# Attention mask added by TensorE, earlier bo and weight splits, activation read from PSUM, and all copies of transposed probabilities on ScalarE

### What does this kernel compute?

```python
x = max(f + (-div(A f) + 0.5 * curvature(B f)) * dt, 0)          # 16 x 512 x 512
# transformer layer, 16 batches, S = D = 512, 16 heads of 32, FF 2048
scale, shift = split(silu(sin_emb(timestep)) @ W_ada + b_ada)
x = ln(x) * (1 + scale) + shift
q, k, v = (x @ Wq + bq), (x @ Wk + bk), (x @ Wv + bv)
scores = (q / sqrt(32)) @ k.T + attention_bias                   # 16 x 16 x 512 x 512
scores = where(src_mask, -inf, scores)
ctx = softmax(scores) @ v
x = x + (ctx @ Wo + bo)
h = ln(x) * g2 + beta2
y = h @ W1 + b1
x = x + (y * sigmoid(1.702 * y)) @ W2 + b2
# adapter of the batch's domain, layer norm, rotation of quadruples by theta and phi
h = gelu(x @ down_W.T + down_b); h = h @ expert_W[d].T + expert_b[d] + emb[d]
x = ln(h @ up_W.T + up_b + x) * gamma + beta
out = rotate(x, theta, phi)
```

### What does the change do?

The mask is no longer added to the bias by POOL; TensorE adds it to each score block in PSUM, as a bf16 product of an identity (`mask_eye`) and the mask rows. DVE's score step then waits for the bias DMA itself. POOL adds `bo` to `xin` at the start of a batch's attention instead of after its third group. ACT makes the high part of the weights at the start of each of the first three groups instead of in their third step. The activation of the feed-forward stage reads PSUM and adds `b1` itself, and DVE's widening step is gone. DVE makes none of the copies of transposed probabilities, ACT all of them.

```diff
--- before.py
+++ after.py
@@ -50,7 +50,6 @@
 F_ITEM = (5, 2, 1, 0)
 S_LEAD, EXP_LEAD = 7, 6
 ENTRIES = 17 * 4
-DVE_TURN = 3
 CTX_PARTS = ((2, 5), (2, 10), (3, 6))
 START = 4
 ROOTS = 12
@@ -435,6 +434,7 @@
         scale_row, shift_row = sb("scale_row", [P, D]), sb("shift_row", [P, D])
         mask8, mask_add = sb("mask8", [P, TB, S], U8), sb("mask_add", [P, TB, S], BF16)
         sel_T = sb("sel_T", [A, A])
+        mask_eye = sb("mask_eye", [P, P], BF16)
         cur = sb("cur", [P, 8])
         xin = sb("xin", [P, TB, D])
         tok = sb("tok", [P, TB, D])
@@ -476,12 +476,12 @@
         proj_full, proj_read = [sem(f"proj_full{s}") for s in range(2)], [sem(f"proj_read{s}") for s in range(2)]
         v_copied = sem("v_copied")
         qk_hi, qk_lo = sem("qk_hi"), sem("qk_lo")
-        bias_masked, score_full, scored, exped, inv_ready, inverted = (
-            sem(n) for n in ("bias_masked", "score_full", "scored", "exped", "inv_ready", "inverted"))
+        eye_ready, score_full, scored, exped, inv_ready, inverted = (
+            sem(n) for n in ("eye_ready", "score_full", "scored", "exped", "inv_ready", "inverted"))
         probT_full, pv_done, ctx_scaled = (sem(n) for n in ("probT_full", "pv_done", "ctx_scaled"))
         turned_copied = [sem(f"turned_copied{u}") for u in range(2)]
         ctx_hi, ctx_lo = sem("ctx_hi"), sem("ctx_lo")
-        z2_ready, res_biased, geled, g_hi, g_lo, ff2_done = (sem(n) for n in ("z2_ready", "res_biased", "geled", "g_hi", "g_lo", "ff2_done"))
+        z2_ready, res_biased, g_hi, g_lo, ff2_done = (sem(n) for n in ("z2_ready", "res_biased", "g_hi", "g_lo", "ff2_done"))
         y_ready, y_biased, hid_wide, hid_ready, mixed, out_ready = (sem(n) for n in ("y_ready", "y_biased", "hid_wide", "hid_ready", "mixed", "out_ready"))
 
         rows_of = lambda t, b: t[b:b + 1].rearrange("o (t p) c -> p (o t) c", p=P)
@@ -504,7 +504,7 @@
             @block.sync
             def _(sp):
                 for signal in (*w_hi, *w_lo, *proj_full, *proj_read, probT_full, tok_ready, mask_ready, mixed, ff2_done,
-                               pv_done, g_lo, turn_lo, scored, *turned_copied, ctx_scaled, bias_masked, out_ready):
+                               pv_done, g_lo, turn_lo, scored, *turned_copied, ctx_scaled, out_ready):
                     sp.sem_inc(signal, START)
                 sp.sem_inc(out_done, 16)
                 for signal in stack_in:
@@ -631,18 +631,8 @@
                     pool.wait_ge(var_ready, count)
                     pool.tensor_tensor(rstd[:, q:q + 1], var[:, q:q + 1], minus_half[:, q:q + 1], ALU.pow).then_inc(rstd_ready, 1)
 
-                def add_mask(b, g, q, halves=(0, 1)):
-                    for h in halves:
-                        pool.wait_ge(bias_in[q][h], 16 * (4 * b + g + 1))
-                        half = prob[:, HG * q + 2 * h:HG * q + 2 * h + 2, :]
-                        pool.tensor_tensor(half, half, mask_add[:, q:q + 1, :].to_broadcast([P, 2, S]), ALU.add).then_inc(bias_masked, 1)
-
-                def group(b, g):
-
-                    split_lo(0, ITEMS[0] * b + W0_QK + g + 2)
-                    for q in range(TB):
-                        add_mask(b, g + 1, q)
-
+                pool.wait_ge(keep["ident_in"], 16)
+                pool.tensor_copy(mask_eye[:], ident[:]).then_inc(eye_ready, 1)
                 for q in range(TB):
                     root(q + 1, q)
                 split_lo(2, W2_QK0)
@@ -650,18 +640,16 @@
                 split_lo(1, W1_V)
                 split_lo(0, W0_QK + 1)
 
-                pool.wait_ge(mask_ready, 1 + START)
-                for q in range(TB):
-                    add_mask(0, 0, q)
                 pool.wait_ge(consts_in, 16 * 12)
                 for b in range(0, B):
 
                     more = b + 1 < B
-                    for g in range(G - 1):
-                        group(b, g)
-                    split_lo(1, ITEMS[1] * b + W1_O)
+                    split_lo(0, ITEMS[0] * b + W0_QK + 2)
                     pool.wait_ge(turn_full, TURNS * b + KB)
                     pool.tensor_tensor(xin[:], xin[:], bcast(row["bo"]), ALU.add).then_inc(xin_biased, 1)
+                    for g in (1, 2):
+                        split_lo(0, ITEMS[0] * b + W0_QK + g + 2)
+                    split_lo(1, ITEMS[1] * b + W1_O)
                     for c in range(2):
                         split_lo(*chunk_item(b, 0, c))
                     for q in range(TB):
@@ -675,12 +663,8 @@
                     pool.tensor_tensor(res[:], res[:], bcast(row["b2"]), ALU.add).then_inc(res_biased, 1)
                     split_lo(*chunk_item(b, 1, 1))
 
-                    if more:
-                        pool.wait_ge(mask_ready, b + 2 + START)
                     for f in range(6, NF):
                         split_lo(*chunk_item(b, f // 4, f % 4))
-                        if more and f >= 8:
-                            add_mask(b + 1, 0, (f - 8) // 2, (f % 2,))
                         if more and f < 6 + TB:
                             root(ROOTS * b + 2 * TB + f - 5, f - 6)
                     if more:
@@ -715,6 +699,10 @@
 
                 def group(b, g):
                     first, last = g == 0, g == G - 1
+                    if not last:
+
+                        act.wait_ge(proj_full[1], FILLS * b + FILL_QK + g + 2 + START)
+                        split_hi(0, ITEMS[0] * b + W0_QK + g + 2)
                     for i in range(16):
                         if i + EXP_LEAD < 16:
                             exp(b, g, i + EXP_LEAD)
@@ -723,12 +711,11 @@
 
                                 act.wait_ge(inverted, G * b + g)
                             exp(b, g + 1, i + EXP_LEAD - 16)
-                        if i % 4 != DVE_TURN:
-                            e = entry(g, i)
-                            act.wait_ge(probT_full, ENTRIES * b + e + 1 + START)
-
-                            act.wait_ge(pv_done, 64 * b + max(16 * g + i // 4 * 4 - 4, 0) + START)
-                            act.activation(probT[:, i % 8, :], turned[e % 2][:], ACT.Copy).then_inc(turned_copied[e % 2], 1)
+                        e = entry(g, i)
+                        act.wait_ge(probT_full, ENTRIES * b + e + 1 + START)
+
+                        act.wait_ge(pv_done, 64 * b + max(16 * g + i // 4 * 4 - 4, 0) + START)
+                        act.activation(probT[:, i % 8, :], turned[e % 2][:], ACT.Copy).then_inc(turned_copied[e % 2], 1)
                         if i == 14:
                             e = scale_entry(g)
                             act.wait_ge(probT_full, ENTRIES * b + e + 1 + START)
@@ -740,10 +727,6 @@
                             q_hi(b, g + 1, i, FILL_QK + g + 1)
                         if i == 4 and last:
                             split_hi(1, ITEMS[1] * b + W1_O)
-                        if i == 2 and not last:
-
-                            act.wait_ge(proj_full[1], FILLS * b + FILL_QK + g + 2 + START)
-                            split_hi(0, ITEMS[0] * b + W0_QK + g + 2)
 
                 def q_hi(b, g, c, fill):
                     if c == 0:
@@ -820,11 +803,11 @@
 
                     def chunk(i, c, last):
                         f, s = 4 * i + c, c % 2
+                        act.wait_ge(proj_full[s], FILLS * b + FILL_F + 2 * i + c // 2 + 1 + START)
+
+                        act.wait_ge(g_lo, NF * b + f - 1 + START)
+                        act.activation(gel[:, s, :], proj[s][:], ACT.Gelu_apprx_sigmoid, bias=col["b1"][:, f:f + 1]).then_inc(proj_read[s], 1)
                         act.wait_ge(proj_read[s], FILLS * b + FILL_F + 2 * i + c // 2 + 1 + START)
-
-                        act.wait_ge(g_lo, NF * b + f - 1 + START)
-                        act.activation(gel[:, s, :], wide[:, s, :], ACT.Gelu_apprx_sigmoid).then_inc(geled, 1)
-                        act.wait_ge(geled, NF * b + f + 1)
 
                         act.wait_ge(ff2_done, NF * b + f - 1 + START)
                         act.activation(parts[:, 2 * s, :], gel[:, s, :], ACT.Copy).then_inc(g_hi, 1)
@@ -928,8 +911,8 @@
                     t.wait_ge(scored, (m - 1 if g or i >= 2 else 64 * b) + START)
                     if q == 0:
                         t.wait_ge(stack_in[j], 64 * (4 * b + g + 1) + 64)
-                    t.matmul(score[i % 2][:], stack[g % 2][:, j, 0, q * P:(q + 1) * P], stack[g % 2][:, j, 1, :], start=True, stop=True) \
-                        .then_inc(score_full, 1)
+                    t.matmul(score[i % 2][:], stack[g % 2][:, j, 0, q * P:(q + 1) * P], stack[g % 2][:, j, 1, :], start=True, stop=False)
+                    t.matmul(score[i % 2][:], mask_eye[:], mask_add[:, q, :], start=False, stop=True).then_inc(score_full, 1)
 
                 def await_turned(b, e):
 
@@ -985,10 +968,12 @@
                         if i % 4 == 1 and not (first and i == 1):
                             pv(b, *((g, i // 4 - 1) if i > 1 else (g - 1, TB - 1)))
 
+                t.wait_ge(eye_ready, 1)
```

(18 more changed lines are left out.)

### What did one profiled run look like?

One profiled execution on the slowest core, in us unless ns is written; L12 is line 12 of the kernel. 1 busy time (PEld: TensorE's weight loads), 2 busy tenths in 40 slices (PEclk: granted clock), 3 DMA queues, 4 the chain that ended last, 5 costly groups with the idle time before them and its releaser, 6 DMA issues.

```text
span 5072.0 us, 69560 instructions
## 1 busy us (share of the span) xinstructions
PE 4190.8 (83%) x24784; PEld 3047.7 (60%) x24784; DVE 3288.4 (65%) x6295; ACT 2343.1 (46%) x4444; POOL 2431.2 (48%) x1148
## 2 busy tenths in 40 slices
PE   7995788887888888888888888887889788888887
PEld 3431566665666566666666666665666565666665
DVE  8981656566665756576666766666766757665764
ACT  0012544546363645546363645545363635445362
POOL 0000564545556464545556464645455554645453
PEclk9995899999989999998999899999989899999999
DMA  3323744536353645435353635545363636445351
GB/s 118 111 92 79 203 147 122 173 97 184 104 175 127 192 127 146 152 110 171 105 175 119 187 123 143 159 116 170 104 182 109 187 127 169 145 119 163 103 168 50
DMA packets 534757, 704.22 MB, mean 139 GB/s; under 512 B 45280, under 2 KB 254992, under 8 KB 534384
## 3 DMA queue, kind: packets, MB, share of 16 engines
q1 hardware_dynamic: 517520, 666.23, 44.5%
q10 hardware_dynamic: 16896, 33.56, 1.8%
HBM read 529.30 MB, written 35.72 MB: 111 GB/s over the span
## 4 chain that ended last, share of the span: by engine, by line
PE 36%; DVE 20%; ACT 10%; issue 7%; POOL 6%; SPq 5%; DMA 5%; ACTq 0%; DVEq 0%; POOLq 0%
PE bank L862 22%; SPq L536 5%; PE bank L907 5%; PE bank L943 3%; DVE parts L1225 3%; PE bank L966 3%; POOL prob L638 2%; POOL w L627 2%; PE bank L931 2%; DVE prob L1133 2%; DVE xin L1095 2%; DMA prob<-in_fside_Bx16xSxS 2%; ACT prob L713 2%; DVE xin L1081 2%; DVE wide L1221 2%
## 5 line engine op out<-in xcount | busy, mean ns | idle before, releaser
L638 POOL TENSOR_TENSOR prob<-prob,mask_add 128x1024 f32<-128x1024 f32 x512 | 1150.5, 2272 | 430.1 <-DMA prob<-in_fside_Bx16xSxS 429.8
L627 POOL TENSOR_TENSOR w<-w_raw,w 128x1024 fp32r<-128x1024 f32 x240 | 605.4, 2522 | 762.0 <-ACT w L704 633.3
L713 ACT ACTIVATE prob<-prob,low 128x512 f32<-128x512 f32 x1024 | 732.7, 717 | 347.4 <-DVE low L1133 346.2
L943 PE MATMUL bank<-ident,prob 128*128 128x128 f32 x4096 | 677.5, 293 | 199.7 <-ACT probT L731 188.3
L943 PEld LDWEIGHTS bank<-ident,prob 128*128 128x128 f32 x4096 | 520.8, 151 | 372.4 <-ACT prob L713 255.7
L1133 DVE CUSTOM_DVE_ANT_0 prob<-bank,prob 128x512 f32<-128x512 f32 x1024 | 695.2, 680 | 0.5 <-issue 0.5
L627 POOL TENSOR_TENSOR stack<-V,stack 128x1024 fp32r<-128x1024 f32 x144 | 356.4, 2476 | 561.6 <-ACT stack L704 561.4
L931 PE MATMUL bank<-stack 128*128 128x512 f32 x1024 | 493.2, 484 | 102.2 <-DMA stack<-parts 55.2
L731 ACT ACTIVATE probT<-bank 128x512 f32<-128x512 f32 x768 | 449.6, 587 | 258.1 <-PE bank L943 257.6
L907 PE MATMUL bank<-xT,w 128*128 128x512 f32 x1152 | 423.6, 472 | 136.6 <-POOL w L627 136.6
L826 ACT ACTIVATE gel<-wide 128x512 f32<-128x512 f32 x256 | 161.9, 632 | 786.3 <-DVE wide L1221 786.3
(11 more groups left out here) (182 smaller groups left out, 6578.7 us busy)
## 6 DMA issues: line engine op xcount, KB each, us to landing
prob<-in_fside_Bx16xSxS SPq DMA_DIRECT2D x512, 512.0 KB, 5.1
stack<-parts SPq DMA_DIRECT2D x1024, 128.0 KB, 2.4
V<-in_L_cond_W SPq DMA_DIRECT2D x256, 256.0 KB, 3.9
w_raw<-in_L_cond_W SPq DMA_DIRECT2D x256, 256.0 KB, 3.0
field<-in_x SPq DMA_DIRECT2D x16, 1024.0 KB, 5.4
x<-total ACTq DMA_DIRECT2D x16, 1024.0 KB, 6.0
xin<-x SPq DMA_DIRECT2D x16, 1024.0 KB, 5.6
w_raw<-in_L_cond_Wv SPq DMA_DIRECT2D x64, 256.0 KB, 2.8
```

The source lines that it names most:

```text
L627: pool.tensor_tensor(w[s][:, 1, :], w_raw[s], w[s][:, 0, :].bitcast(F32), ALU.subtract).then_inc(w_lo[s], 1)
L638: pool.tensor_tensor(half, half, mask_add[:, q:q + 1, :].to_broadcast([P, 2, S]), ALU.add).then_inc(bias_masked, 1)
L713: act.activation(prob[:, i, :], prob[:, i, :], ACT.Exp, bias=low[:, i:i + 1], scale=-1.0, accum_out=total[:, g % 2, i:i + 1]).then_inc(exp ...
L943: mm = t.transpose(turned[e % 2][:, k * P:(k + 1) * P], prob[:, i, k * P:(k + 1) * P], ident[:])
```

### How long did it take before?

| | before |
|---|---|
| median of 3 runs | 5038.13 us (5034.03 to 5039.47) |
| the profiled execution's own time | 5074.56 us |
| span of its trace | 5072.0 us |
| mean granted TensorE clock | 0.921 |
| TensorE (PE) busy | 4190.8 us, 83% of the span |
| VectorE (DVE) busy | 3288.4 us, 65% |
| ScalarE (ACT) busy | 2343.1 us, 46% |
| GpSimd (POOL) busy | 2431.2 us, 48% |

### What happened to the run time?

Change in run time: -0.44%.

| | before | after |
|---|---|---|
| median | 5038.13 us (5032.97 to 5039.47, 5 runs) | 5013.89 us (5010.14 to 5020.92, 5 runs) |
| ratio to before, 95% interval | | 0.9956 (0.994 to 0.9973) |
| the profiled execution's own time | 5074.56 us | 5020.92 us |
| mean granted TensorE clock | 0.921 | 0.933 |
| POOL busy | 2431.2 us | 1272.0 us |

The change saves 24 us, 0.5%, or 1.5 us a batch.

The account below looks back on a forecast made before the run. TensorE and its inputs were taken to bound the kernel. Gains of 14.5 us a batch against costs of 7, 5 and 1 gave -1.5 us a batch, -24 us in all: 5014 us, range 4925 to 5120.

Parts of the forecast that it names:

- The early split: Weight split at the group's start on ACT: ACT stands some 5 us in group two, less in three; cost 5 us a batch.
- The feed-forward stage: Feed-forward stretch: 7.46 us without TensorE, 4.5 of it waiting for low parts; no widening or POOL mask adds returns 7 us.
- The bo add: Late in attention: a 5.01 us DVE context step beside POOL's bo add precedes a TensorE gap; early bo returns 4 us.
- the products: 64 mask products a batch on TensorE in attention, up to 16 us, counted as a 7 us cost because of gaps.
- the chain: Mask add between bias DMA and score step (2.15 us) leaves the chain: gain of 2 us a batch.
- other low parts: Less POOL traffic beside the low parts outside the feed-forward term: gain of 1.5 us a batch, by judgement.
- ACT's further copies: ACT's 16 more copies a batch, 0.59 us each, fall mostly into idle time: cost of 1 us a batch.

### Why the forecast time was met although its steps were not

The forecast was 5014 us, as a sum of about -1.5 us a batch. The measured time is 5013.89 us. It was met by luck: two errors of the same size cancelled.

**The main cause of the measured outcome.** The early weight split costs nearly all that the rest of the change gains. With the split alone put back into the third step of each group the kernel took 4812.56 us: the split costs 201 us, 12.6 us a batch, and the rest of the change gains 226 us, 14.1 us a batch. The difference is the measured 24 us. The prediction had the same two sides at 5 and 6.5 us.

**The early split, forecast as a cost of 5 us a batch, cost 12.6.** The prediction said that ACT would stand some 5 us at the start of the second group and less at that of the third. ACT stood 6.07 and 5.62 us for the weight's DMA in the batch read, and TensorE was idle for 4.69 and 4.23 us behind it. With the late split ACT waited 2.5 and 0.7 us in the whole run, instead of 86.3 and 82.6 us. The new place could not be free: the sync queue issues this weight only behind the last bias transfer of the group before, at 2550.50, when ACT already stood waiting, and ACT could start at 2556.25.

The step that failed is what the prediction made of this. It argued that TensorE would wait for that weight in any case. That holds in part for the second group, which got 3.0 us shorter with the late split; in the kernel before TensorE had waited 2.38 us for that weight. It does not hold for the third, whose new weight, for the output projection, nobody needs until attention is over: 5.2 us. The first group was 4.0 us shorter, and there the cause is another. The early split also brings POOL's low part, and behind it the bo add, forward, so that this add of 4.53 us stands beside a low part on DVE, which took 4.75 us; with the late split all 128 such low parts took 0.69 us at most. ACT's stall also holds up the sync queue, which began the 16 transfers of the next query and key parts 5.4 us later; TensorE waited for these only 1.1 us a batch more.

**The clock, not in the sum.** The two levels of TensorE's clock are 1.2 and 2.4 GHz; a mean of 0.933 over 5018.9 us is 673 us at the lower, one of 0.957 over 4806.6 us is 413 us. After the 2.85 us gap in the first group a score product took 0.79 us, against 0.48 us just before the gap. The difference of 260 us is 16 us a batch at half rate, worth at most 8 of the 12.6 us. How much of it is the clock alone was not separated. The Trainium skill, TensorE: Matmul & The Clock Gate, Part 1, says that the throttled state is the default and that activity releases it; by that, gaps cost more than their own length, and the trace agrees: the granted clock of the second group's window was 0.90 with the stall and 1.00 without.

**The feed-forward stage, forecast as 7 us, gained 7.4** (92.81 to 85.40 us). The size was right, the reason only half. The prediction named the widening on DVE and POOL's mask adds as one cause. Put back alone, the widening cost nothing (85.50 us), the mask adds 2.9 us (88.27 us). Slow steps on DVE for the next input were there before, 1976 and 1890 ns on average to scale and to shift it, and 724 ns each after. But with the widening alone back the shift step took 2223 ns and the stage still 85.50 us, so these steps alone do not set the stage: it took the mask adds together with the widening to lose 7.4 us.

**The bo add, forecast to return 4 us, returned nothing.** The fourth group and the stretch behind it did get shorter by 3.8 us through it (24.03 + 12.45 against 21.67 + 11.01 us). But the add had to stand somewhere, and in the first group it cost 6.2 us. With the add late again, and the early split kept, the kernel took 5003.66 us. The prediction read the collision rightly where it was and did not look at what the add would stand beside where it went. This loss depends on the early split. With the split late, none of the 16 bo adds stood beside a DVE step of over 1 us, and the fourth group kept its short 21.0 us; there the early add may well return its gain, but no run takes it away in that kernel.

**The mask, forecast as +7 us for the products, -2 for the chain and -1.5 for other low parts.** Without any mask the kernel was 3.2 us a batch faster, half of what was put down; with the early split undone, leaving the products out gained 4.2 us. The 64 products are 15 us of TensorE's time at the 0.23 us each that they take at full rate. The prediction let gaps absorb half. It left out the clock: without the products the mean granted clock fell from 0.933 to 0.924 (with the split late from 0.957 to 0.941), and with the early split the second and third group became no shorter at all. The lower clock was worth at most 1.4 us in each of them, by an estimate from the time at the lower level, and the wait for the next weight grew by 0.6 and 0.5 us; the rest of the 3.7 us of 16 products is not placed. The mask adds on POOL cost 8.1 us a batch, of which the prediction had counted 3.5 beside its share of the feed-forward gain. The move of the mask as a whole gains 4.9 us a batch (5091.73 with the mask back on POOL).

**ACT's further copies, forecast as +1 us,** were not tried apart, and the 14.1 us that the rest of the change gains are not all accounted for. The feed-forward stage gives 7.4 us and the move of the mask 2.0 us outside it (4.9 less 2.9); the bo add gives nothing beside the early split. The other 4.7 us a batch stay open: the copies that DVE no longer makes, and the bo add once the split is late, are the candidates, and no run separates them. The range of 4925 to 5120 us held the time, but the kernel with the late split lies far below it: the sum had no room for either side's true size.

### What carries over to other kernels?

An engine that works in order pays for an early operation with everything behind it: before moving a weight's conversion forward, read when its DMA is issued and when it lands; if that is later than the new place, the engine waits for the DMA and so do its followers, here for 201 us. A change of several parts that moves the time little should be taken apart, as its parts can be worth ten times their sum: here -226 and +201 us. When an operation that slows its neighbour is moved, look for the neighbour it gets. And an experiment that leaves out TensorE work can measure less than the work, as here waits and the clock took part of it back, so read the granted clock of both runs beside the time.

### What did the runs show of the hardware?

A DVE step with two SBUF inputs that began beside a long POOL add ended only after it: 4.75 us beside a POOL add of 4.53 us, 0.69 us without. In all 16 batches the step ended 0.55 us after the add. The score step, with one input in PSUM, took 680 ns on average before, with POOL busy 65.24 of 122.00 us, and 681 ns after. The Trainium skill, GPSIMD Engine Reference, 1. Specifications, names this contention for DVE instructions with two SBUF inputs; the trace agrees, by the 4.75 us of the step with two such inputs and the unchanged score step.

The sync queue took 10.25 us to issue 16 transfers of the query and key parts, 0.64 us each, in the second group of the late split. The 6 bias transfers behind them span 11.70 us, but that is mostly the queue waiting for TensorE's transposed blocks, 696.5 us over the run. That the queue is near to being the next limit is not shown.

With 64 small products a batch taken out of TensorE's work its mean granted clock fell, from 0.933 to 0.924 with the early split and from 0.957 to 0.941 with the late one.
